# Graph attention with residual and layer norm: both attention terms computed beside the edge blocks, projections in 64x64 tiles

### What is the reference?

```python
# x: 50000 x 768 (12 heads of 64), 25000 edges (src, dst), dst sorted
hh  = x.reshape(n, H, D)
ft  = einsum('nhd,ed->nhe', hh, W_fc)
a1  = einsum('nhd,hd->nh', ft, attn_l);  a2 = einsum('nhd,hd->nh', ft, attn_r)
e   = leaky_relu(a1[src] + a2[dst], 0.2)
ee  = exp(e - segment_max(e, dst)[dst])
alpha = ee / segment_sum(ee, dst)[dst]
agg = segment_sum(alpha[:, :, None] * ft[src], dst)
res = einsum('nhd,ed->nhe', hh, W_res)
out = layernorm(x + relu((res + agg).reshape(n, H * D)))
```

### What was edited?

In the node stage the two extra columns, the copy of the terms and the table are gone, and `w_res` has 128 columns instead of 130. In the edge stage a1 of the sources comes from TensorE: xs is turned too, copied by ScalarE to `xsT`, and multiplied with the vectors in `u_att`, as a2 was before. The two projections that accumulate in `proj` are cut into four 64x64 quarters for each chunk, since the weight matrices have only their two diagonal 64x64 blocks. The rings hold six blocks instead of eight. The normalisation of both blocks moves from VectorE to ScalarE, as one activation with scale rstd and bias -mean times rstd. The order of the steps within a pair is changed on all engines.

```diff
-        w_node = sb("w_node", [P, C, PAIR])
+        w_res = sb("w_res", [P, P])
         w_agg = sb("w_agg", [P, P])
-        u_dst = sb("u_dst", [P, C, 32])
+        u_att = sb("u_att", [P, 2, C, 32])
...
-                            last = nc.tensor.matmul(ps[:, c // 3, c % 3, :], xT[:, t % 2, c * P:(c + 1) * P],
-                                                    w_node[:, c, :], start=True, stop=True)
+                            last = nc.tensor.matmul(ps[:, c * P:(c + 1) * P], xT[:, t % 2, c * P:(c + 1) * P],
+                                                    w_res[:], start=True, stop=True)
...
-                            ps = proj_ps(t)
-                            nc.vector.tensor_copy(terms[:, s, j, :].rearrange("p (b c w) -> p b c w", b=2, c=3),
-                                                  ps[:, :, :, 2 * D:PAIR]).then_inc(terms_used, 1)
-                            for b in range(2):
-                                cut = slice(b * (F // 2), (b + 1) * (F // 2))
-                                last = nc.vector.scalar_tensor_tensor(
-                                    out=res[:, s, j, cut].rearrange("p (c w) -> p c w", c=3),
-                                    in0=ps[:, b, :, 0:2 * D], scalar=0.0,
-                                    in1=xin[:, s, j, cut].rearrange("p (c w) -> p c w", c=3),
-                                    op0=ALU.max, op1=ALU.add, accum_out=part[:, s, j, b:b + 1])
-                            last.then_inc(proj_used, 1)
+                                wait(dve, stored[s], 16 * lap)
+                            nc.vector.scalar_tensor_tensor(
+                                out=res[:, s, j, :], in0=proj_ps(t), scalar=0.0, in1=xin[:, s, j, :],
+                                op0=ALU.max, op1=ALU.add, accum_out=part[:, s, j, :]).then_inc(proj_used, 1)
...
-            R = 8
+            R = 6
...
                     def step(pair):
+                        if (b := pair(2)) and b.w > 1:
+                            take_dst(b.blks[1])
+                        if b := pair(-2):
+                            hold(pool, out_idx_set, b.p + 1)
+                            for e in b.blks:
+                                hold(pool, norm_odd_set if e.m else norm_set, b.p + 1)
+
+                                nc.gpsimd.indirect_dma_start(
+                                    out=out, out_offset=bass.IndirectOffsetOnAxis(ap=out_idx[:, e.s:e.s + 1], axis=0),
+                                    in_=res2[:, e.s, :], in_offset=None,
+                                    bounds_check=N - 1, oob_is_err=False).then_inc(out_done[e.s], 16)
                         if b := pair(3):
                             hold(pool, idx_set, b.p + 1)
-                            hold(pool, res_set, 2 * b.p - R + 2)
-                            for e in b.blks:
-                                gather(e, xd[:, e.s, :], x, 1, xd_in)
-                            for e in b.blks:
-                                if not b.level:
-                                    gather(e, edge_terms[:, e.s, 0:H], table, 0, terms_in)
-                                else:
-                                    take(e)
-                        if (b := pair(2)) and not b.level:
-                            for e in b.blks:
-                                gather(e, xs[:, e.s, :], x, 0, xs_in)
+                            take_src(b.blks[0])
                         if b := pair(-1):
                             hold(pool, var_set, b.p + 1)
                             nc.gpsimd.tensor_tensor(rstd2[:, b.slots, 0], var2[:, b.slots, 0],
                                                     half[:].to_broadcast([P, b.w]), ALU.pow).then_inc(rstd_set, 1)
-                        if b := pair(-2):
-                            hold(pool, out_idx_set, b.p + 1)
-                            for e in b.blks:
-                                hold(pool, norm_set, e.n + 1)
-
-                                nc.gpsimd.indirect_dma_start(
-                                    out=out, out_offset=bass.IndirectOffsetOnAxis(ap=out_idx[:, e.s:e.s + 1], axis=0),
-                                    in_=res2[:, e.s, :], in_offset=None,
-                                    bounds_check=N - 1, oob_is_err=False).then_inc(out_done[e.s], 16)
+                        if b := pair(3):
+                            take_dst(b.blks[0])
+                            if b.w > 1:
+                                take_src(b.blks[1])
...
                     def project_node(b):
-                        wait(pe, res_set, b.n)
+                        hold(pe, res_set, b.n)
                         for c in range(C):
-                            nc.tensor.matmul(proj[:, c * P:(c + 1) * P], xdT[:, b.s, c * P:(c + 1) * P],
-                                             w_node[:, c, 0:P], start=(c % 4 == 0), stop=False)
+                            for i, j in QUARTERS:
+                                at, to = slice(D * i, D * i + D), slice(D * j, D * j + D)
+                                last = nc.tensor.matmul(proj[to, i, c, :], xdT[at, b.s, c * P + D * j:c * P + D * j + D],
+                                                        w_res[at, at], start=(c == 0), stop=False)
+                        last.then_inc(node_projected, 1)
 
                     def project_sums(b):
-                        pe.wait_ge(aggT_set, b.n + 1)
+                        hold(pe, aggT_set, b.n + 1)
                         for c in range(C):
-                            last = nc.tensor.matmul(proj[:, c * P:(c + 1) * P], aggT[:, b.q, c * P:(c + 1) * P],
-                                                    w_agg[:], start=False, stop=(c in (3, C - 1)))
+                            for i, j in QUARTERS:
+                                at, to = slice(D * i, D * i + D), slice(D * j, D * j + D)
+                                last = nc.tensor.matmul(proj[to, i, c, :], aggT[at, b.i, c * P + D * j:c * P + D * j + D],
+                                                        w_agg[at, at], start=False, stop=(c == C - 1))
                         last.then_inc(proj_done, 1)
 
-                    def score_pair(b):
+                    def score_part(b, m, rows_t, slot_of):
+                        for k in range(C // 2):
+                            for q in range(2):
+                                for e in b.blks:
+                                    g, c = e.m + 2 * q, q * (C // 2) + k
+                                    last = nc.tensor.matmul(score_ps[32 * g:32 * g + 32, :], u_att[:, m, c, :],
+                                                            rows_t[:, slot_of(e), c * P:(c + 1) * P],
+                                                            start=(m == 1 and k == 0), stop=(m == 0 and k == C // 2 - 1))
+                        return last
...
                     def step(pair):
                         now, soon, later = pair(), pair(1), pair(2)
                         a, b = (now.blks + [None])[:2] if now else (None, None)
                         la, lb = (later.blks + [None])[:2] if later else (None, None)
                         if a:
+                            project_node(a)
                             sum_by_node(a)
+                        if soon:
+                            score_src(soon)
                         if la:
-                            turn(la)
+                            turn_dst(la)
                         if a:
-                            project_node(a)
                             project_sums(a)
-                        if soon:
-                            wait(pe, alpha_set, soon.p)
-                            wait(pe, den_set, soon.p)
-                            hold(pe, exp_done, soon.p + 1)
-                            hold(pe, below_set, soon.p + 1)
-                            nc.tensor.transpose(wm_ps[:, 0, :, :, :].rearrange("p q m h -> p (q m h)")[:, 0:M2],
-                                                weightT[:, soon.i, :], ident[0:M2, 0:M2])
-                            nc.tensor.transpose(wm_ps[:, 1, :, :, :].rearrange("p q m h -> p (q m h)")[:, 0:M2],
-                                                top[:, soon.i, :], ident[0:M2, 0:M2]).then_inc(wm_done, 1)
+                        if la:
+                            turn_src(la)
                         if b:
                             sum_by_node(b)
                         if soon:
-                            pe.wait_ge(wm_set, soon.p + 1)
-                            pe.wait_ge(same_set, soon.p + 1)
-                            for e in soon.blks:
-                                last = nc.tensor.matmul(den_ps[:, e.m, :], same[:, e.s, :], wmd[:, soon.k, 0, e.m, :],
-                                                        start=True, stop=True)
-                            last.then_inc(den_done, 1)
-                        if lb:
-                            turn(lb)
+                            turn_weights(soon)
                         if b:
```

(175 more changed lines are left out.)

85 lines of the change are left out of this document (38 added, 47 removed).

### What did one profiled run look like?

How to read it: one execution, slowest core, us unless ns; L and a number is a source line. 1 busy time by engine, 2 the same in 40 slices (tenths; PEclk the granted TensorE clock), 3 DMA queues, 4 the chain that set the end, 5 groups by cost and what they waited for, 6 DMA issues and landing times.

```text
span 2086.0 us, 62919 instructions
## 1 busy us (share of the span) xinstructions
PE 1977.1 (95%) x19296; PEld 1898.1 (91%) x19296; DVE 1528.9 (73%) x5017; ACT 1205.4 (58%) x2087; POOL 1336.6 (64%) x1696
## 2 busy tenths in 40 slices
PE   6999999999999995999999999999999999999994
PEld 6999999999999995898999998999999998999984
DVE  5888888888888885667767767767766766776763
ACT  4888888888888884444444444444444444444441
POOL 2444444444444445688888878888888887888852
PEclk9999999999999997999999999999999999999997
DMA  6999999999999997555556666666666666666631
GB/s 238 365 398 396 396 394 398 398 394 396 398 394 397 397 396 258 154 151 164 171 171 185 185 175 190 195 186 196 199 189 196 204 190 193 205 199 193 207 118 43
DMA packets 172737, 535.82 MB, mean 257 GB/s; under 512 B 57851, under 2 KB 86173, under 8 KB 172692
## 3 DMA queue, kind: packets, MB, share of 16 engines
q1 hardware_dynamic: 118420, 325.42, 43.3%
q0 software_dynamic: 54272, 209.83, 31.4%
HBM read 326.57 MB, written 235.18 MB: 269 GB/s over the span
## 4 chain that ended last, share of the span: by engine, by line
issue 27%; POOL 26%; PE 4%; POOLq 2%; DVE 1%; ACT 1%; DMA 0%; ACTq 0%; DVEq 0%
POOL xs L530 9%; POOL out_dram L566 8%; POOL xd L530 3%; POOL rstd L559 3%; POOL edge_terms L530 2%; PE psum L605 1%; PE psum L580 1%; PE psum L611 1%; POOLq L57 1%; POOLq L530 1%; PE psum L590 0%; ACT xdT L688 0%; DMA xd<-in_x_dram,idx 0%; POOLq L58 0%; DVE res L728 0%
## 5 line engine op out<-in xcount | busy, mean ns | idle before, releaser
L237 PE MATMUL psum<-w_node,xT 128*128 128x130 f32 x4704 | 592.9, 276 | 2.2 <-DVE res L295 2.2
L237 PEld LDWEIGHTS psum<-w_node,xT 128*128 128x128 f32 x4704 | 559.1, 191 | 2.4 <-issue 2.4
L356 POOL TENSOR_SCALAR negmean<-part 128x1 f32<-128x1 f32 x392 | 202.7, 517 | 404.6 <-DVE res L295 403.4
L683 ACT COPY aggT<-psum 128x768 f32<-128x768 f32 x201 | 160.6, 799 | 511.9 <-PE psum L580 455.1
L265 ACT ACTIVATE junk<-res,negmean 128x768 f32<-128x768 f32 x392 | 368.2, 939 | 116.5 <-POOL negmean L356 116.5
L295 DVE SCALAR_TENSOR_TENSOR res<-psum,xin 128x384 f32<-128x384 f32 x784 | 401.4, 548 | 0.0
L605 PE MATMUL psum<-w_node,xdT 128*128 128x128 f32 x2412 | 313.8, 280 | 34.6 <-DVE res L728 34.4
L825 DVE TENSOR_SCALAR res<-res,negmean,rstd 128x768 f32<-128x768 f32 x201 | 127.9, 679 | 288.7 <-POOL rstd L559 288.7
L605 PEld LDWEIGHTS psum<-w_node,xdT 128*128 128x128 f32 x2412 | 286.8, 193 | 56.8 <-DVE res L728 56.8
L248 PE MATMUL psum<-ident,xin 128*128 128x128 f32 x2352 | 322.4, 274 | 11.1 <-DMA xin<-in_x_dram 11.1
L611 PE MATMUL psum<-w_agg,aggT 128*128 128x128 f32 x2412 | 312.5, 280 | 0.0
(11 more groups left out here) (84 smaller groups left out, 2275.8 us busy)
## 6 DMA issues: line engine op xcount, KB each, us to landing
xin<-in_x_dram SPq DMA_DIRECT2D x196, 768.0 KB, 7.4
out_dram<-res SPq DMA_DIRECT2D x195, 768.0 KB, 5.1
dst_row<-in_dst_rows_dram SPq DMA_DIRECT2D x100, 128.0 KB, 4.8
apart<-apart_rows SPq DMA_DIRECT2D x402, 3.0 KB
xd<-in_x_dram,idx POOLq DMA_INDIRECT x201
out_dram<-res,out_idx POOLq DMA_INDIRECT x201, 4.1
passed_terms<-wmd SPq DMA_DIRECT2D x200, 0.2 KB
edge_terms<-source_terms,idx POOLq DMA_INDIRECT x196
```

Source lines behind the costliest of these rows:

```text
L237: last = nc.tensor.matmul(ps[:, c // 3, c % 3, :], xT[:, t % 2, c * P:(c + 1) * P], w_node[:, c, :], start=True, stop=True)
L356: nc.gpsimd.tensor_scalar(negmean[:, s, j, :], part[:, s, j, 0:1], part[:, s, j, 1:2], -1.0 / F, ALU.add, ALU.mult).then_inc(mean_ready, 1)
```

### How fast was the old version?

| what | value |
|---|---|
| time, median of 3 runs | 2087.72 us (2087.62 to 2087.77) |
| profiled execution's own time | 2088.2 us |
| its span | 2086.0 us |
| TensorE (PE) busy | 1977.1 us, 95% |
| VectorE (DVE) busy | 1528.9 us, 73% |
| GpSimd (POOL) busy | 1336.6 us, 64% |
| ScalarE (ACT) busy | 1205.4 us, 58% |

### What was predicted before the run?

TensorE bounds the node stage; GpSimd's queue bounds the edge stage at 12.05 us a pair, then TensorE at 11.0. Saving 98 x 1.05 = 103 us plus 4 in the node stage gave 1982 us, range 1905 to 2085.

### Faster or slower?

The kernel now needs 7.0% more time.

The changed kernel takes 2233.74 us (median of four runs, 2228.79 to 2237.53) against 2087.74 us before: a ratio of 1.0698, 95% interval [1.0666, 1.073], 146 us slower. One of the four executions of the kernel before took 3338.42 us and does not enter the ratio. The profiled execution has a span of 2235.2 us.

What follows compares the result with a forecast made beforehand.

Steps and rivals of the forecast that it cites:

- GpSimd sets the pace and loses 2.6 us a pair: Edge stage: GpSimd's queue bounds a pair at 12.05 us; without two gathers of edge terms it needs about 9.4 us.
- TensorE takes over and then needs 10.6 us a pair, 11.0 with waits: Edge stage: TensorE becomes the bound, 11.1 - 0.3 + 2.0 - 2.2 = 10.6 us a pair; waits between engines make 11.0.
- Half the columns over four concurrent tiles: Edge-stage projections: 48 quarter instructions at 0.014 us take 0.67 us, allowed 0.8, instead of 1.34 us.
- The rival named in the prediction: Edge-stage quarters issue no faster than 0.025 us: projection 1.2 us, pair 12.8 us, about 2160 us; chance of slower 0.23.
- the 2.2 us booked: Edge stage: TensorE's saving a pair from cutting four projections of 1.34 us into quarters, allowed 0.8 us each.
- ScalarE takes the normalisation and stays under: Edge stage: ScalarE takes VectorE's normalisation and two more copies, reaching about 8.7 us a pair without becoming the bound.
- Node stage: 4 us booked: Node stage: dropping two of 130 moving columns saves at most 1% of 392 blocks of 2.00 us, booked as 4 us.

### Why was the prediction wrong?

**The main cause, which the prediction did not have.** The time was forecast to fall by 106 us to 1982 us and rose by 146 us. The first step that failed is a term put at nothing without a reason: the return of TensorE to the start of its edge loop. That loop over three pairs now holds 3 x 294 = 882 matmul instructions and as many weight loads, 1764 in all (976 before, in a loop of four pairs), waits and counters not included. At each of 28 returns to its start TensorE stood still for 3.25 to 5.02 us, 114.3 us together, with nothing that it waited for on another engine. Behind 27 of them the granted clock was 0.50 to 0.65 over the next 4.3 us, that is, TensorE ran there mostly or wholly at its 1.2 GHz level; behind one return that was looked at closely the sums by node took 2.86 us, and 1.50 us a little later. With the loop written out and nothing else altered the kernel took 2090.49 us: the returns cost 143 of the 146 us.

Two further runs show that it is the length of the body, and not the jump by itself or the counting that the waits in a loop need. With the projections put back into whole products, the same loop of three pairs holds 900 instructions, and TensorE stopped nowhere. With the body of the loop of the unchanged kernel written out twice, 1952 instructions, the same stops appeared there (3.3 us each, 2115.9 us in all instead of 2087.79). Instruction traffic tells the two kinds of loop apart: 0.41 and 0.39 MB with bodies of 976 and 900 instructions, 4.83 and 2.02 MB with 1764 and 1952. From 1000 to 1500 us the changed kernel fetched 107 packets of instructions in 12 laps, and the kernels with the short bodies none.

The Trainium skill, page "Runtime: NRT & Kernel Launch", section "Instruction fetch mechanics", states that instructions are fetched ahead in straight order in 16 KiB blocks of 256, and that a taken branch to a block outside the window of two that is held must wait for a fetch. By that rule a long loop stops at its returns and the same instructions written out do not; the traces agree, with 28 stops at 4.83 MB against none of that kind at 3.95 MB. The width of the window does not agree: by two blocks, 512 instructions, the returns of the kernel before would have stopped too, and with a body of 976 none of them did, so here the measurement decides. The same section gives TensorE's store as 128 KiB, 2048 instructions; these runs bracket the limit between bodies of 976 and 1764 counted matmuls and loads, with waits and register instructions on top.

**"GpSimd sets the pace and loses 2.6 us a pair": right.** Without the gathers of the attention terms (2.0 us busy and 0.6 us of issue a pair) GpSimd was busy 293.23/41.0 = 7.2 us a pair in the written-out kernel, against 401.78/41.5 = 9.7 us before, and no longer sets the pace: it waits for ScalarE and VectorE. The other 0.5 us of the fall in busy time lies mostly in its remaining DMA instructions, of which the stores went from 1211 to 1016 ns.

**"TensorE takes over and then needs 10.6 us a pair, 11.0 with waits": the first half right, the size wrong, and so no gain was left even without the stops.** In the written-out kernel TensorE is busy 483.52/41.0 = 11.8 us a pair and a pair takes 12.2 us, where it took 12.05 us before. Three parts of the sum were too small. The start was put at 11.1 us a pair, added up from the pitches of single groups; by TensorE's busy time before it was 483.77/41.5 = 11.7 us. A projection in quarters was put at 0.8 us; where no wait falls into it, it takes 0.86 us from its start to the next group's (1398.89 to 1399.75). The rest is about 0.4 us. Groups that follow a change between whole-array work and quarters or four column groups ran longer: sums by node behind quarters took 1399.75 to 1401.29 = 1.54 us to the next start, and 1.34 us before; turning a block took 0.80 us between column groups and quarters, where the prediction had 0.65. The Trainium skill, page "TensorEngine Tiling (Array Packing)", section "Key Properties", says that changing the tiling mode drains TensorE. The longer groups agree with that, though no run took the changes apart from the rest, so this third part is argued and not shown. The waits, put at 0.4 us a pair, were 0.4 us.

**"Half the columns over four concurrent tiles": right in kind.** 48 quarter instructions last 0.93 us with 0.22 us for one, so one begins every (0.93 - 0.22)/47 = 0.015 us; the forecast was 0.014. The rival named in the prediction, quarters that issue no faster than 0.025 us for a time of about 2160 us, did not happen; its sum also adds 0.6 us of waits where the forecast adds 0.4. That the kernel became slower, as it warned, came from the returns of the loop, which it does not have either. With whole projections and all else as changed TensorE needed 13.2 us a pair and the kernel 2194.2 us. So quarters save 13.2 - 11.8 = 1.4 us of TensorE's work a pair, not the 2.2 us booked.

**"ScalarE takes the normalisation and stays under": right.** It was busy 355.23/41.0 = 8.7 us a pair in the written-out kernel, the figure forecast.

**Node stage: 4 us booked, 5.5 us measured.** Right in size. Between these 5.5 us and the 0.15 us a pair lost over 98 pairs (15 us) the written-out kernel should be some 9 us above the kernel before; it was 2.7 us above. Where the other 6 to 7 us lie stays open.

### What carries over to other kernels?

When a change cuts matmuls into smaller ones, count the instructions of the loop that holds them, beside the columns that they move: here 1764 instead of 976 turned a change worth about nothing into a loss of 7%. Look at the instruction queue's bytes and at idle time without a releaser ahead of the first instruction of the body; if both have grown, write the loop out, which gave back 143 us here, and only then judge the arithmetic. A shorter body was measured only with the quarters gone; with the quarters kept it stays untried. And when the engine that sets the pace is relieved, size the next one by its busy time per turn, for at 11.7 of 12.05 us it leaves almost nothing to win.

### What was not expected of the hardware?

A return to the start of a long loop stopped TensorE for 3.1 to 5.0 us, at bodies of 1764 and 1952 instructions; the same instructions in straight order showed no stop of that size (at most 1.5 us without a releaser).

The length of a stop does not settle what the granted clock does behind it. With the long loop of the changed kernel it was 0.50 to 0.65 over the next 4.3 us behind 27 of 28 stops. With the loop of the kernel before made twice as long, a stop of 3.29 us was followed by 0.64 and a stop of 3.33 us by 1.00; the twelve instructions of the sums by node lasted 2.90 us behind the first and 1.58 us behind the second. What decides between the two was not found.
